# Offsets and masks moved to rows by TensorE, normalization on GpSimd, buffers cleared ahead of loads

**Profiler page.** One profiled execution on the slowest core, in us unless ns is written; L12 is line 12 of the kernel. 1 busy time (PEld: TensorE's weight loads), 2 busy tenths in 40 slices (PEclk: granted clock), 3 DMA queues, 4 the chain that ended last, 5 costly groups with the idle time before them and its releaser, 6 DMA issues.

```text
span 136.5 us, 4694 instructions; the slowest of 8 cores (124.9 to 136.5 us)
## 1 busy us (share of the span) xinstructions
PE 111.7 (82%) x2057; PEld 82.8 (61%) x2057; DVE 70.0 (51%) x210; ACT 60.2 (44%) x132; POOL 8.3 (6%) x20
## 2 busy tenths in 40 slices
PE   6937999699999599999989939628999896997700
PEld 2623586467668575777778414518989785785600
DVE  0079826453340838865638870645047638456520
ACT  3064739565440609487714010239924481433600
POOL 8000300000000003000000000000050000030000
PEclk9995599955555559999999995995599999999995
DMA  2994259000000000000000000000000000000001
GB/s 53 233 264 83 28 89 277 4 5 5 2 5 0 0 5 5 0 5 5 5 5 2 5 0 0 0 0 0 0 0 5 0 5 0 5 0 5 5 20 33
DMA packets 4447, 3.96 MB, mean 29 GB/s; under 512 B 2403, under 2 KB 3654, under 8 KB 4424
## 3 DMA queue, kind: packets, MB, share of 16 engines
q1 hardware_dynamic: 4136, 3.52, 10.7%
q10 hardware_dynamic: 288, 0.10, 0.3%
HBM read 3.47 MB, written 0.15 MB: 27 GB/s over the span
## 4 chain that ended last, share of the span: by engine, by line
PE 59%; DVE 21%; issue 5%; DMA 4%; ACT 4%; DVEq 0%; ACTq 0%
PE psum L967 14%; PE psum L901 14%; PE psum L917 6%; DMA params_sb<-params 4%; PE psum L952 4%; PE psum L978 4%; PE psum L1114 3%; PE psum L928 3%; PE psum L1132 1%; PE psum L1166 1%; DVE es L809 1%; DVE st L807 1%; PE psum L1255 1%; PE psum L1223 1%; PE psum L1094 1%
## 5 line engine op out<-in xcount | busy, mean ns | idle before, releaser
L901 PE MATMUL psum<-zero 128*128 128x128 f16 x421 | 33.5, 237 | 0.0
L901 PEld LDWEIGHTS psum<-zero 128*128 128x128 f16 x421 | 27.6, 107 | 6.2 <-issue 2.7
L967 PE MATMUL psum<-prod,zt 30*64 30x42 f32 (+16 forms) x720 | 20.8, 264 | 1.5 <-issue 1.5
L967 PEld LDWEIGHTS psum<-prod,zt 30*64 30x64 f32 x720 | 18.0, 166 | 4.3 <-issue 3.2
L572 DVE TENSOR_SCALAR vy<-ay 128x240 f32<-128x240 f32 (+1 forms) x18 | 4.9, 273 | 15.6 <-ACT ay L408 15.5
L408 ACT ACTIVATE ay<-psum 128x240 f32<-128x240 f32 (+1 forms) x18 | 6.3, 348 | 12.3 <-PE psum L928 12.2
L978 PE MATMUL psum<-wdcn_sb,xq 64*30 64x288 f32 x160 | 8.0, 554 | 3.3 <-DVE xq L566 3.3
L603 DVE TENSOR_TENSOR prod<-vm,ax 128x450 f32<-128x450 f32 (+1 forms) x18 | 9.6, 535 | 2.1 <-PE psum L967 1.1
L917 PE MATMUL psum<-img,w_sb 128*64 128x288 f32 x48 | 8.0, 492 | 2.3 <-DVE img L748 2.3
L417 ACT ACTIVATE ax<-ax 128x450 f32<-128x450 f32 (+1 forms) x18 | 9.2, 508 | 0.6
L414 ACT ACTIVATE ax<-psum 128x450 f32<-128x450 f32 (+1 forms) x18 | 8.5, 474 | 0.6
(11 more groups left out here) (196 smaller groups left out, 156.6 us busy)
## 6 DMA issues: line engine op xcount, KB each, us to landing
wdcn_sb<-wdcn SPq DMA_DIRECT2D x2, 288.0 KB, 5.8
pick_sb<-pick SPq DMA_DIRECT2D x1, 576.0 KB, 6.0
w_sb<-w SPq DMA_DIRECT2D x2, 192.0 KB, 5.1
pick_sb<-pick SPq DMA_DIRECT2D x1, 384.0 KB, 6.2
img<-ximg SPq DMA_DIRECT2D x1, 340.0 KB, 4.8
selp_sb<-selp SPq DMA_DIRECT2D x1, 288.0 KB
out<-result SPq DMA_DIRECT2D x1, 144.0 KB
wk_sb<-wk SPq DMA_DIRECT2D x1, 128.0 KB, 2.5
```

What stands on the lines that cost most here:

```text
L901: last = mm(tile[:, SPARE:512], zero16[:, 0:128], zero16[:, SPARE:512], start=False, stop=True, skip_group_check=True)
L967: last = mm(at(sums[s], (r0 - sums_start(l, s)) * W + ca, [(W, r1 - r0), (1, cb - ca)]), zt[own, cx, k], at(prod[k % 2][own, :], (r0 - fir ...
```

**Old kernel.**

| what | value |
|---|---|
| median time of 3 runs | 138.3 us (137.69 to 138.54) |
| the profiled execution's time, its span on the slowest core | 138.52 us, 136.5 us |
| spans of cores 0 to 7 | 125.6, 127.5, 135.8, 124.9, 128.0, 136.5, 128.6, 124.9 us |
| PE, DVE, ACT busy on core 5 | 111.7 (82%), 70.0 (51%), 60.2 (44%) us |
| first offset convolution on core 5 | 6.00 to 7.91 us |
| parameters landed, first operation on them (DVE) | 7.25 us, 7.27 us |
| first select of rows (PE), first addition of a tap | 19.07 us, 22.5 us |
| second layer: offsets read by DVE, first addition | 50.62 us, 59.32 us |
| granted clock from 25.0 to 44.2 us, cores 0 to 7 | 0.91, 1.00, 0.54, 1.00, 0.91, 0.55, 1.00, 0.91 |
| granted clock from 44.2 to 50.6 us, cores 2 and 5, the others | 0.52 and 0.50, 1.00 |

**Task.**

```python
for l in range(2):                       # deformable layers
    om = conv3x3(x, w_off) + b_off       # 27 channels
    dy, dx, mask = om[:, 0:18:2], om[:, 1:18:2], sigmoid(om[:, 18:27])
    py, px = row + ky + dy, column + kx + dx           # for each of 9 taps
    s = bilinear_sample(x, py, px) * mask
    y = einsum('bckhw,ock->bohw', s, w) + b
    y = relu((y - mean) * rsqrt(var + 1e-5) * gamma + beta)
    x = y if l == 0 else x + y
x = gated_block(x)                       # two 3x3 convolutions and a gate
out = attention_block(x)
```

**Patch.**

- The quarters' parts are moved by TensorE: matmuls with a 0/1 matrix write them into two PSUM banks, in the order of `offs`, with the two rows of constants that a transfer used to place. VectorE and ScalarE then copy one bank each into `offs`.
- The tiles' PSUM banks are in another order; ScalarE copies four tiles and VectorE the last.
- The branch's condition comes of two comparisons on GpSimd and a sum over partitions on TensorE.
- The normalization's coefficients are worked out on GpSimd; the root is taken as exp(-0.5 ln(v)).
- VectorE clears its buffers without waiting for the parameters, which are now loaded ahead of the offset weights.
- The numbers of filling matmuls are changed in five places (44 to 12 twice, 3 to 1, 3 to 2, 16 to 36).

The diff, without the buffers' declarations, the loads, the general path and the constants:

```diff
@@ -147,12 +147,12 @@
 
 
 ACT_CLIPS = ((0, 1, 2, 3, 4, 5, 6, 7, 8),) * 2
-FIRST = ("woff0", "params")
+FIRST = ("params", "woff0")
 SPARE = 384
 
-FILL = {"zs0": 44, "zs1": 44, "first0": 8, "first1": 8, "ready0": 12, "ready1": 12, "tap0": 3, "tap1": 3, "start": 12, "x1": 16, "x2": 47, "x3": 28, "input0": 26, "sums0": 30, "split0": 18, "exp0": 12, "input1": 10, "sums1": 16, "split1": 18,
+FILL = {"zs0": 12, "zs1": 12, "first0": 8, "first1": 8, "ready0": 12, "ready1": 12, "tap0": 1, "tap1": 2, "start": 12, "x1": 36, "x2": 47, "x3": 28, "input0": 26, "sums0": 30, "split0": 18, "exp0": 12, "input1": 10, "sums1": 16, "split1": 18,
         "exp1": 12}
-SECOND = ("selp", "selx")
+SECOND = ("selp", "selx", "grid")
 NEXT = ("woff1", "wdcn1", "xrel1")
 
 
@@ -171,11 +171,13 @@
 
         psum = ctx.enter_context(nc.psum_tensor("psum", [128, 8, 512], F32))
         sums = [psum[s // 2 * C:(s // 2 + 1) * C, s % 2, :] for s in range(GROUPS)]
-        zfull = [psum[:, b:b + 2, :] for b in (6, 2, 4, 0, 6)]
+        zfull = [psum[:, b:b + 2, :] for b in (4, 6, 2, 4, 6)]
+        moved = [psum[:, b, 0:HALF] for b in range(2)]
+        beyond_reach = psum[2 * BLOCK:3 * BLOCK, 1, HALF:HALF + QUARTER]
         offsets = psum[:, 0, 0:QUARTER]
         ydist, mdist, xdist = ((psum[:, b, :], psum[:, b + 3, :]) for b in (2, 3, 4))
 
-        const = {n: sb(f"{n}_sb", list(v.shape), v.dtype) for n, v in a.items() if n not in ("ximg", "grid", "xrel0", "xrel1", "marks", "wqr")}
+        const = {n: sb(f"{n}_sb", list(v.shape), v.dtype) for n, v in a.items() if n not in ("ximg", "xrel0", "xrel1", "marks", "wqr")}
         woff0, woff1, wdcn0, wdcn1, params, selp, selx = (const[n] for n in ("woff0", "woff1", "wdcn0", "wdcn1", "params", "selp", "selx"))
         boff, bn = params[:, 0:2], params[:, 2:12].rearrange("p (l n) -> p l n", l=2)
         late = [n for n in const if n not in FIRST + SECOND + NEXT + ("wdcn0",)]
@@ -282,6 +286,8 @@
 
         ZB = TAPS * C // 2
 
+        ACT_Z, DVE_Z = (0, 1, 2, 3), (4,)
+
         def z_copies(eng, l, tiles, copy, copied):
 
             for cx in tiles:
@@ -291,7 +297,12 @@
 
         def z_copied(pe, l, cx):
 
-            pe.wait_ge(sem("z_act"), l * NT + cx + 1)
+            copied, tiles = ("z_act", ACT_Z) if cx in ACT_Z else ("z_dve", DVE_Z)
+            pe.wait_ge(sem(copied), l * len(tiles) + tiles.index(cx) + 1)
+
+        def offsets_half(b):
+
+            return offs[:, GUARD + b * HALF:GUARD + (b + 1) * HALF]
 
         def in_tiles(l, b):
 
@@ -370,13 +379,21 @@
             nc.gpsimd.memset(offs[:], 0.0).then_inc(sem("offs_cleared"), 1)
             for buf in (img[1], img[2], img[3], rest, ublk):
                 nc.gpsimd.memset(buf[:], 0.0).then_inc(sem("pool_cleared"), 1)
+            pool.wait_ge(sem("params_loaded"), 16)
+            nc.gpsimd.tensor_scalar(bnw[:, :, 0], bn[:, :, 4], EPS, None, ALU.add).then_inc(sem("bn_variance"), 1)
+            nc.gpsimd.tensor_tensor(bnw[:, :, 3], bn[:, :, 0], bn[:, :, 3], ALU.subtract).then_inc(sem("bn_step"), 1)
+            pool.wait_ge(sem("bn_root"), 2)
+            nc.gpsimd.tensor_tensor(bnw[:, :, 2], bnw[:, :, 0], bn[:, :, 1], ALU.mult).then_inc(sem("bn_step"), 1)
+            pool.wait_ge(sem("bn_step"), 2)
+            nc.gpsimd.tensor_tensor(bnw[:, :, 3], bnw[:, :, 3], bnw[:, :, 2], ALU.mult).then_inc(sem("bn_step"), 1)
+            pool.wait_ge(sem("bn_step"), 3)
+            nc.gpsimd.tensor_tensor(bnw[:, :, 3], bnw[:, :, 3], bn[:, :, 2], ALU.add).then_inc(sem("bn_step"), 1)
             pool.wait_ge(sem("pool_cleared"), 5)
             for l in range(2):
 
-                pool.wait_ge(sem("mask_low"), l + 1)
-                for q in range(4):
-                    nc.gpsimd.tensor_copy(offs[3 * BLOCK:3 * BLOCK + ONE, GUARD + q * QUARTER:GUARD + (q + 1) * QUARTER],
-                                          mlo16[BLOCK * q:BLOCK * q + ONE, :]).then_inc(sem("mask_low_moved"), 1)
+                pool.wait_ge(sem("cut"), l + 1)
+                nc.gpsimd.tensor_scalar(far16[:, 0, :], cut[:], REACH[l] - REACH_MARGIN, None, ALU.is_gt).then_inc(sem("far_marked"), 1)
+                nc.gpsimd.tensor_scalar(far16[:, 1, :], cut[:], REACH_MARGIN - REACH[l], None, ALU.is_lt).then_inc(sem("far_marked"), 1)
             for x in range(2):
 
                 pool.wait_ge(sem("k_copied"), x + 1)
@@ -389,14 +406,14 @@
         def _(act):
             for n in FIRST:
                 act.dma_start(const[n][:], a[n]).then_inc(sem(f"{n}_loaded"), 16)
-            act.wait_ge(sem("bn_step"), 1)
-            nc.scalar.activation(bnw[:, :, 1], bnw[:, :, 0], ACT.Sqrt).then_inc(sem("bn_step"), 1)
-            act.wait_ge(sem("bn_step"), 2)
             nc.scalar.preload_act_table_set("natural_log_exp_and_others")
+            act.wait_ge(sem("bn_variance"), 1)
+            nc.scalar.activation(bnw[:, :, 1], bnw[:, :, 0], ACT.Ln).then_inc(sem("bn_root"), 1)
+            act.wait_ge(sem("bn_root"), 1)
+            nc.scalar.activation(bnw[:, :, 0], bnw[:, :, 1], ACT.Exp, scale=-0.5).then_inc(sem("bn_root"), 1)
             act.wait_ge(sem("x_loaded"), 16)
             nc.scalar.copy(*in_tiles(0, 0)).then_inc(sem("in_tiles"), 1)
-            act.wait_ge(sem("bn_step"), 6)
-            act.wait_ge(sem("dve_cleared"), 7)
+            act.wait_ge(sem("dve_cleared"), 6)
 
             def narrow(l):
                 for k in range(TAPS):
@@ -429,10 +446,15 @@
                 nc.scalar.activation(sigm[:], sigm[:], ACT.Ln, bias=1.0).then_inc(sem("sigmoid"), 1)
                 act.wait_ge(sem("sigmoid"), 3 * l + 2)
                 nc.scalar.activation(sigm[:], sigm[:], ACT.Exp, scale=-1.0).then_inc(sem("sigmoid"), 1)
-                z_copies(act, l, range(NT), nc.scalar.copy, "z_act")
+                z_copies(act, l, ACT_Z[0:2], nc.scalar.copy, "z_act")
+                act.wait_ge(sem("offs_cleared"), 1)
+                act.wait_ge(sem("both_moved"), l + 1)
+                nc.scalar.copy(offsets_half(1), moved[1]).then_inc(sem("offs_act"), 1)
+                z_copies(act, l, ACT_Z[2:4], nc.scalar.copy, "z_act")
                 deform(act, l, narrow)
 
                 act.wait_ge(sem("pool_cleared"), 5)
+                act.wait_ge(sem("bn_step"), 4)
                 act.wait_ge(sem("ysum_done"), l + 1)
                 for j, r0, r1, s in joined_parts(l)[0]:
                     of = slice(s // 2 * C, (s // 2 + 1) * C)
@@ -538,11 +560,7 @@
                 dve.wait_ge(sem(name), count)
 
             v.memset(zero16[:], 0.0).then_inc(sem("zero_ready"), 1)
-            w("params_loaded", 16)
-
-            v.tensor_scalar(bnw[:, :, 0], bn[:, :, 4], EPS, None, ALU.add).then_inc(sem("bn_step"), 1)
-            v.tensor_tensor(bnw[:, :, 3], bn[:, :, 0], bn[:, :, 3], ALU.subtract).then_inc(sem("bn_diff"), 1)
-            for buf in (vm[0], vm[1], lse4, reach):
+            for buf in (vm[0], vm[1], lse4):
                 v.memset(buf[:], 0.0).then_inc(sem("dve_cleared"), 1)
             v.memset(mpad[:], MASKED).then_inc(sem("dve_cleared"), 1)
 
@@ -552,16 +570,11 @@
             v.memset(beyond[C:2 * C, HR + 1, :], MASKED).then_inc(sem("beyond_cleared"), 1)
             v.memset(ones[:], 1.0).then_inc(sem("dve_cleared"), 1)
             v.memset(t3[:], 0.0).then_inc(sem("dve_cleared"), 1)
-            w("bn_step", 2)
-            v.reciprocal(bnw[:, :, 0], bnw[:, :, 1]).then_inc(sem("bn_step"), 1)
-            w("bn_step", 3)
-            v.tensor_tensor(bnw[:, :, 2], bnw[:, :, 0], bn[:, :, 1], ALU.mult).then_inc(sem("bn_step"), 1)
-            w("bn_step", 4)
-            w("bn_diff", 1)
-            v.tensor_tensor(bnw[:, :, 3], bnw[:, :, 3], bnw[:, :, 2], ALU.mult).then_inc(sem("bn_step"), 1)
-            w("bn_step", 5)
-            v.tensor_tensor(bnw[:, :, 3], bnw[:, :, 3], bn[:, :, 2], ALU.add).then_inc(sem("bn_step"), 1)
-            w("dve_cleared", 7)
+            v.memset(offset_rows[:], 0.0).then_inc(sem("rows_marked"), 1)
+            w("rows_marked", 1)
+            for q in range(4):
+                v.memset(offset_rows[BLOCK * q:BLOCK * q + 2 * TAPS, :], 1.0).then_inc(sem("rows_marked"), 1)
+            w("dve_cleared", 6)
             w("x_loaded", 16)
             v.tensor_copy(*in_tiles(0, 1)).then_inc(sem("in_tiles"), 1)
 
@@ -656,40 +671,29 @@
                 v.scalar_tensor_tensor(out=lo16[:], in0=cut[:], scalar=OFFSET_MAX, in1=hi16[:],
                                        op0=ALU.min, op1=ALU.subtract).then_inc(sem("off_low"), 1)
 
-                if l == 0:
-                    w("second_loaded", 16 * (len(SECOND) + 2))
-                for q in range(4):
-                    v.tensor_copy(offs[0:ONE, GUARD + q * QUARTER:GUARD + (q + 1) * QUARTER],
-                                  hi16[BLOCK * q:BLOCK * q + ONE, :]).then_inc(sem("off_moved"), 1)
+                w("far_counted", l + 1)
+                v.tensor_reduce(reach[:], beyond_reach[0:1, :], AX, ALU.max).then_inc(sem("reach_step"), 1)
+                w("reach_step", l + 1)
```

(116 more changed lines are left out.)

**Predicted.** Bounds named: TensorE's wait at the start, the slowest core's low clock, the second layer's copies. Sum: 138.3 - 5.5 - 2.5 - 0.4 + 0.5 = 130.4 us; predicted 130, 8 times in 10 between 121.5 and 135.5.

**Outcome.** Faster: a run takes 6.1% less time than it did.

The changed kernel takes 129.9 us (129.3 to 132.5 over 4 runs) where the kernel before takes 138.4 us (137.7 to 138.7): a ratio of 0.939, 95% interval 0.928 to 0.949. The ratio is of the fast executions alone; two more executions of the changed kernel, outside the four, took 133.4 and 133.6 us. Cores that keep the full clock in the first layer's taps now end at 120.4 to 123.2 us.

What follows compares the result with a forecast made beforehand.

Steps and rivals of the forecast that it cites:

- The tiles start 2.8 us earlier: Kernel start: with clears ahead of the load and one table, both copies end near 8.5 us; about 2.8 us gained.
- Another 3 us from the clock and the fewer fills, so that the taps begin 5.5 us earlier: First layer's tiles: clock stays up and 44 fills (2.88 us) become 12, another 3 us; taps begin some 5.5 us earlier.
- the moves' 1.2 us: Before the taps: TensorE moves and two evictions replacing sixteen small copies cost about 1.2 us, mostly under the tile copies.
- In the second layer 0.4 us gained: Second layer, start to first addition: moves, eviction, tile copies, first columns take 8.4 us against 8.7; 0.4 us gained.
- Two fewer fills in each of eight taps save 2.5 us: First layer's taps, slowest core at the lower level: three fills take 0.50 us; two fewer in eight taps save about 2.5.
- The 20 more fills may cost 0.5 us: Ahead of the second convolution: 20 more fills may cost 0.5 us.
- Some core still falls, as the taps are less filled: First layer's taps: some core still expected at the lower level, taps being less filled; if none falls, about 121 us.
- the 11.6 us between cores: Slowest core ends 11.6 us after the fastest, by its clock alone, being at the lower level from 26 to 50 us.

Runs made afterwards that it cites:

- the early start alone: Kernel before with clears ahead of parameters, parameters loaded first, normalization on GpSimd, one table; copies and all fills as before: 131.95 us beside 137.1 us.
- the seven kernels above: Changed kernel (129.9 us); it with early start undone (130.9), 16 fills (128.5), three tap fills (129.3); kernel before with start and fills (128.6), loads held (129.3), start only (131.95).

**Why the prediction was right, and which steps were not.**

**Main cause.** The time is that of the slowest core, and before, that was a core whose TensorE stopped for 1.15 us at 25 us, just after a burst of late weight loads (282 GB/s from 20 to 23 us). Its clock then fell to the lower level for 23.9 us, through seven of the first layer's nine taps. With the two largest of those loads held back, and nothing else changed, the kernel before took 129.3 us instead of 137.1, and no core stopped or slowed in those taps. The change doesn't remove the stop, which began at 25.3 to 26.0 us on three cores in its profile too. It brings the taps' start forward, from 22.48 to 18.21 us on the slowest cores compared, so that four taps and a half instead of nearly two are done at the full clock when it comes, and the low stretch was 6.8 to 13.7 us. To this comes what the cores gain by the start itself: the tiles begin at 8.29 instead of 11.23 us on these two, at 8.2 to 10.2 instead of 11.0 to 11.7 us over all. With the early start alone the kernel took 131.95 us instead of the 137.1 us of the kernel before in the same job, the larger part of the gain. The start and the new numbers of fills in the taps and ahead of the second convolution, with the old copies, took 128.6 us in a job in which the kernel before took 135.0; the change as a whole took 129.9 us beside 138.4.

**The time and the direction** were right: 130 us forecast, 129.9 measured. So close a hit is in part luck. The taps began 1.2 us later than forecast, and the second layer's start lost 0.6 us where 0.4 were to be gained. In return the slow core's taps took 3.1 us less instead of 2.5, the stage ahead of the second layer's tiles 1.2 us less instead of 0.5 more, and the second layer's taps 0.4 us less, which the sum didn't have.

**"The tiles start 2.8 us earlier"** was right: 2.94 us. Both copies were done at 5.7 us, earlier than the 8.5 us of the prediction, and the clock stayed full from 8.3 to 18.2 us, as forecast.

**"Another 3 us from the clock and the fewer fills, so that the taps begin 5.5 us earlier"** was the mis-sized step. The stretch from the tiles' start to the first addition shrank by 1.33 us, from 11.25 to 9.92, and the taps began 4.27 us earlier. The prediction counted the clock and the 32 fewer fills side by side. On core 5 before, where the tiles ran at the lower level and took 5.05 us, the fills did end 1.9 us after the last copy into `offs`. But on core 3 before, at the full clock with all 44 fills, the stretch took 8.87 us, and TensorE still had to wait for that copy:

```profile
13.83 2.63 PE L901 MATMUL psum<-zero 128*128 128x128 f16 x44
...
16.28 0.85 DVE L688 COPY offs<-mhi 27x144 f16<-27x144 f16 x4
...
17.19 0.28 PE L939 MATMUL psum<-offs,selp_sb 64*32 64x216 f16 x4 [0.15 <-DVE offs L688]
```

So with the clock up, the fills filled a wait for VectorE's copies and there was little left to gain by cutting them. A filling instruction costs its time only where nothing else is late. And the prediction put the moves' 1.2 us "mostly under the tile copies". They aren't: with the early start, the old copies and 44 fills the same stretch takes 9.23 us, so the moves, with the new order of tiles and the 12 fills, add 0.7 us to it.

**"In the second layer 0.4 us gained"** had the wrong sign: 8.76 us before, 9.32 us after on the cores compared, and 8.76 us with the old copies. TensorE, in order, waits 0.59 us for GpSimd's comparisons, and moves the mask's parts behind a tile and twelve fills.

**"Two fewer fills in each of eight taps save 2.5 us"** named a real saving and sized it too high. At the full clock it is 0.8 us over the first layer's taps (13.4 against 12.6 us, with three fills a tap and with one), and at the lower level 0.2 us a tap, 1.6 us over eight (an estimate from taps of 2.8 and 2.6 us). The slowest core's taps took 3.1 us less, 21.74 to 18.62, and most of that is the shorter low stretch: with the early start alone and three fills kept, the slowed cores' taps took 19.1 to 19.9 us.

**"The 20 more fills may cost 0.5 us"** isn't borne out, and they seem to gain. At the full clock the stage to the second layer's tiles takes 4.87 us with 16 fills and with 36. But with 16 of them again one core of eight waited 2.26 us, fell to the lower level and took 6.31 us for the stage, and the kernels with 16 fills show such stages, 5.66 to 6.60 us, on 17 of 32 cores, those with 36 on none. On the slowest cores compared the stage shrank from 6.27 to 5.06 us. Other parts of these kernels differ too, so the size of the gain isn't shown; with the 16 fills put back alone the kernel took 128.5 us.

**"Some core still falls, as the taps are less filled"** was right in the fact, but the reason isn't borne out: cores fell with three fills a tap as well, two in the kernel before and three with the early start alone. What they had in common was the stop. The prediction took the 11.6 us between cores for a matter of the clock alone. The row that told more was in the chain that ended last, on core 5 before:

```profile
24.24 0.87 PE psum L967 x29
25.11 1.15 issue
26.26 0.25 PE psum L967
```

**What the stop is.** That it comes of the loads is shown, by holding them back. That it is TensorE's instructions arriving late is argued: the stop waits for no semaphore, it falls at the same addition on every core of a kernel, the two places found in one kernel lie 128 matmuls with their 128 weight loads apart, and the profile counts, on a queue whose engine it doesn't name, 18 transfers of instructions, 0.29 MB, through the same DMA engines as the weights. It isn't simply the burst's own time: on core 5 before, the engines' busy share was down to 0.04 from 24.0 us on and the stop began at 25.11 us, while with the early start and the new fills but the old copies one core stopped at 23.9 us, inside the burst. The Trainium skill, page "Runtime: NRT & Kernel Launch", section "Instruction fetch mechanics", says that an engine's instructions are refilled in blocks of 16 KiB over a DMA queue of its own, mostly hidden. The trace agrees with the block (0.29 MB in 18 transfers), and if the stop is such a refill, it wasn't hidden here, for 1.0 to 1.8 us on three of eight cores. The order in which the DMA engines serve the two queues wasn't tried.

**What to carry to other kernels.**

When one core of eight ends late, look at its timeline for a stop without a releaser just ahead of where the clock falls, and at what the DMA engines do then; large constants that are needed late are better loaded after the stretch that can't bear a stop. Here this was tried on the kernel before alone; the changed kernel with these loads held back wasn't run. What a kernel gains by starting earlier can be more, or less, than the time it starts earlier, when a disturbance comes at nearly the same time either way. And before copies off the critical engine are replaced by matmuls on it, compare the stretch from the first input to the first use at the same clock: 0.7 and 0.55 us were lost here in the two layers, while the kernel as a whole gained 8.5.

**What the runs showed of the hardware.**

- In the profiled executions of the seven kernels above and of the kernel before, twelve cores stopped for 0.93 to 3.08 us ("issue") in the first layer's taps, and on all twelve the clock then fell to the lower of its two levels, for 6.8 to 23.9 us. Of five that stopped for 0.51 to 0.87 us there, one fell.
- The stops have fixed places: in the kernel before, all that fell among the first layer's additions came ahead of the 40th addition of the second tap (five cores, 0.24 to 1.19 us), in the changed kernel behind the 20th of the fifth (three cores).
- The lower level, 1.2 GHz, held for 17.2 us in which TensorE was recorded busy throughout.
- The same program on eight cores stops on some and not on others, and on other ones in the next execution: the kernel before took 129.8 us once and 139.5 us another time in the same job.
- On GpSimd a comparison with a scalar, 128x144 f32 into f16, took 0.57 us; a minimum with a scalar of the same size and types took VectorE 0.23 us.
